# Low parts of the masks' composite weights: a TensorE product and a ScalarE copy in place of a GpSimd subtraction

### What is the reference?

```python
x = x + layernorm(recurrent(layernorm(x)))          # (2, 2048, 256); a complex linear scan over time
x = x + layernorm(experts(layernorm(x)))

# in experts(x), for each of the 8 experts
xe = x + w @ mask_up_W.T                             # w: soft weights of 8 masks per token
gate = silu(fused_linear(xe, gate_W, gate_qa, ...))
up = fused_linear(xe, up_W, up_qa, ...)
out = fused_linear(gate * up, down_W, down_qa, ...)
```

### Which lines change?

The copy in fp32 and GpSimd's subtraction are dropped. ScalarE copies the 48 rows rounded as before (the highs). TensorE then adds to the same bank the product of a negated identity and the rounded rows, so that the bank holds the exact rows less the rounded ones, and ScalarE copies 16 of these rows over (the lows). The bank comes free with that second copy. The negated identity is made once, by ScalarE, at the start. The orders on TensorE and ScalarE are laid out anew around it.

```diff
+            def mask_less_high(n):
+                if n == 0:
+                    pe.wait_ge(minus_ready, 1)
+                pe.wait_ge(mask_high, n + 1)
+                p, c = divmod(n, 2)
+                rows = slice(64 * (p % 2) + 32, 64 * (p % 2) + 48)
+                mm(bank_y[n % 2][:, 0:CHUNK], minus_ident[rows, :], mask_w[rows, p // 2, c * CHUNK:(c + 1) * CHUNK],
+                   False, True).then_inc(mask_rest, 1)
...
-            for n in range(4):
-                mask_mm(n)
+            mask_mm(0)
+            mask_mm(1)
+            for n in (0, 1):
+                mask_less_high(n)
+                mask_mm(n + 2)
             hidden_rows(2)
+            for n in (2, 3):
+                mask_less_high(n)
+                mask_mm(n + 2)
+            hidden_rows(3)
             for n in (4, 5):
-                mask_mm(n)
-            hidden_rows(3)
+                mask_less_high(n)
+                mask_mm(n + 2)
             for n in (6, 7):
-                mask_mm(n)
+                mask_less_high(n)
...
-            def mask_parts(n):
+            def mask_highs(n):
                 p, c = divmod(n, 2)
                 o = 64 * (p % 2)
                 act.wait_ge(mask_full, n + 1)
                 if n == 0:
                     act.wait_ge(mask_zero, 1)
-                wait(act, mask_ready, n - 1)
-                fn(mask_t[n % 2][o + 32:o + 48, :], bank_y[n % 2][o + 32:o + 48, 0:CHUNK], ACT.Copy)
                 fn(mask_w[o:o + 48, p // 2, c * CHUNK:(c + 1) * CHUNK], bank_y[n % 2][o:o + 48, 0:CHUNK], ACT.Copy)\
+                    .then_inc(mask_high, 1)
+
+            def mask_lows(n):
+                p, c = divmod(n, 2)
+                o = 64 * (p % 2) + 32
+                act.wait_ge(mask_rest, n + 1)
+                fn(mask_w[o:o + 16, p // 2, c * CHUNK:(c + 1) * CHUNK], bank_y[n % 2][o:o + 16, 0:CHUNK], ACT.Copy)\
                     .then_inc(mask_done, 1)
...
+            act.wait_ge(ident_in, 16)
+            fn(minus_ident[:, :], ident[:, :], ACT.Copy, scale=-1.0).then_inc(minus_ready, 1)
...
             trig(2)
             for n in (0, 1):
-                mask_parts(n)
+                mask_highs(n)
             square_sine(2)
-            mask_parts(2)
+            mask_lows(0)
             trig(3)
+            mask_lows(1)
             squares(2)
+            mask_highs(2)
             square_sine(3)
-            mask_parts(3)
+            mask_highs(3)
             squares(3)
             set_of("natural_log_exp_and_others")
+            mask_lows(2)
             for i in (2, 3):
                 modulus(i)
+            mask_lows(3)
             root_logarithm(2)
-            mask_parts(4)
+            mask_highs(4)
             root_logarithm(3)
+            mask_highs(5)
             for i in (2, 3):
                 inverse_root(i)
             halves_of(SPLIT_AT[0])
-            for n in range(5, 2 * PAIRS):
-                mask_parts(n)
+            for n in (4, 5):
+                mask_lows(n)
+            for n in (6, 7):
+                mask_highs(n)
+            for n in (6, 7):
+                mask_lows(n)
...
-                tt(dst, mask_t[n % 2][o:o + 16, :], dst.bitcast(F32), ALU.subtract).then_inc(mask_ready, 1)
...
             cross(2)
-            masks_low(range(3), q_ready, 3)
             cross(3)
-            masks_low((3, 4), q_ready, SLABS)
             for i in (2, 3):
                 turned_real(i)
-            masks_low(range(5, 2 * PAIRS), mr_ready, SLABS)
```

More of the change, by code:

```diff
@@ L75, in build @@
         ident, onehot = sb("ident", [P, P]), sb("onehot", [P, E])
+        minus_ident = sb("minus_ident", [P, P], F32R)
         raw = sb("raw", [P, NRAW, 512])
@@ L135, in build @@
         b2 = [tile(acts, 20), tile(late, 27)]
-        mask_t = [tile(late, 15)[:, 0:CHUNK], late[:, 512 * 19 - CHUNK:512 * 19]]
         mask_raw = [tile(late, 20 + i)[:, 0:CHUNK] for i in range(NMASK)]
@@ L203, in build @@
             "wg_full", "wg_ready", "bias_full", "bias_ready", "prep_e", "prep_l", "prep_done", "onehot_done")
-        chunk_hi, chunk_rest, chunk_scaled, mask_full, mask_ready, mask_done, mask_zero = named(
-            "chunk_hi", "chunk_rest", "chunk_scaled", "mask_full", "mask_ready", "mask_done", "mask_zero")
+        chunk_hi, chunk_rest, chunk_scaled, mask_full, mask_high, mask_rest, mask_done, mask_zero, minus_ready = named(
+            "chunk_hi", "chunk_rest", "chunk_scaled", "mask_full", "mask_high", "mask_rest", "mask_done", "mask_zero", "minus_ready")
         var1, rs1_ready, xn_ready, xt_full, xt_ready, gx_full, ga_full, th_ready, tg_ready, sums_ready, step_turned = named(
@@ L460, in mask_mm @@
                         last = mm(bank_y[n % 2][:, at:at + width], mask_l[:, k, p // 2, e, :], weights[:, at:at + width],
-                                  (k, at) == (0, 0), k == KH - 1)
+                                  (k, at) == (0, 0), False)
                 last.then_inc(mask_full, 1)
+            def mask_less_high(n):
[6 more added lines that the diff above has]
+                   False, True).then_inc(mask_rest, 1)
             def out_bias():
@@ L621, in first_low_rank_mask @@
                 pe.wait_ge(st_copied, 2)
-                pe.wait_ge(mask_ready, 2 * PAIRS)
+                pe.wait_ge(mask_done, 2 * PAIRS)
                 low_rank_mask(0, 0)
```

### What does the profiler show before the change?

How to read it: one execution, slowest core, us unless ns; L and a number is a source line. 1 busy time by engine, 2 the same in 40 slices (tenths; PEclk the granted TensorE clock), 3 DMA queues, 4 the chain that set the end, 5 groups by cost and what they waited for, 6 DMA issues and landing times. The chain is left out here.

```text
span 288.9 us, 3002 instructions; the slowest of 8 cores (284.3 to 288.9 us)
## 1 busy us (share of the span) xinstructions
PE 219.4 (76%) x990; PEld 147.0 (51%) x990; DVE 170.9 (59%) x350; ACT 123.7 (43%) x208; POOL 144.4 (50%) x129
## 2 busy tenths in 40 slices
PE   0689621990899840551799799999999999999990
PEld 0643221480877640340656465667566655765690
DVE  0579978999999999999668401630132023203225
ACT  1337666809459820602368361442545154302210
POOL 0130332886824389588647291587285637510312
PEclk9999955796559995558569759999999999999997
DMA  6948000022041420104116035240242020000002
GB/s 137 307 126 265 22 0 0 1 70 68 8 129 49 114 71 1 34 7 130 32 48 143 1 85 148 69 123 2 79 133 68 0 86 0 2 0 0 0 2 73
DMA packets 13905, 19.03 MB, mean 66 GB/s; under 512 B 2241, under 2 KB 12098, under 8 KB 13890
## 3 DMA queue, kind: packets, MB, share of 16 engines
q1 hardware_dynamic: 13170, 18.70, 22.7%
q10 hardware_dynamic: 720, 0.13, 0.5%
HBM read 18.31 MB, written 0.52 MB: 65 GB/s over the span
## 5 line engine op out<-in xcount | busy, mean ns | idle before, releaser
L1032 DVE TENSOR_TENSOR tmp<-tmp,bank_r 128x512 f32<-128x512 f32 (+1 forms) x12 | 8.2, 687 | 50.0 <-ACT tmp L1209 37.9
L386 PE MATMUL bank_yy<-late 128*128 128x128 f32 (+2 forms) x192 | 27.1, 310 | 9.9 <-issue 9.9
L1503 POOL TENSOR_TENSOR hid_lo<-tmp,hid_hi 128x512 fp32r<-128x512 f32 (+1 forms) x15 | 20.3, 1363 | 27.6 <-ACT hid_hi L1209 27.4
L386 PEld LDWEIGHTS bank_yy<-late 128*128 128x128 f32 x192 | 26.9, 227 | 11.6 <-issue 11.6
L1503 POOL TENSOR_TENSOR raw<-raw,gu_hi 128x480 f32<-128x480 f32 x16 | 20.2, 1286 | 11.2 <-ACT gu_hi L1209 11.2
L1209 ACT ACTIVATE hid_hi<-tmp 128x512 fp32r<-128x512 f32 (+1 forms) x15 | 9.3, 632 | 23.3 <-DVE tmp L1040 23.3
L399 PE MATMUL bank_yy<-ident,late 128*128 128x128 f32 x32 | 6.9, 389 | 13.9 <-DVE late L775 13.9
L1503 POOL TENSOR_TENSOR var_eps<-mv,powers 128x2 f32<-128x2 f32 (+1 forms) x10 | 3.4, 336 | 27.9 <-DVE mv L763 27.9
L1209 ACT ACTIVATE late<-bank_yy 16x480 f32<-16x480 f32 (+1 forms) x12 | 8.5, 712 | 18.1 <-POOL mask_w L1503 16.9
L1054 DVE TENSOR_TENSOR lr_d<-bank_d,wrep 128x512 f32<-128x512 f32 x4 | 2.8, 691 | 20.8 <-PE bank_d L386 20.8
L1209 ACT ACTIVATE gu_hi<-raw 128x480 fp32r<-128x480 f32 x16 | 8.9, 594 | 14.2 <-DMA raw<-in_w_gu 14.2
(11 more groups left out here) (318 smaller groups left out, 709.6 us busy)
## 6 DMA issues: line engine op xcount, KB each, us to landing
late<-in_w_gu SPq DMA_DIRECT2D x16, 240.0 KB, 3.5
raw<-in_w_gu SPq DMA_DIRECT2D x16, 240.0 KB, 2.9
late<-in_x SPq DMA_DIRECT2D x4, 512.0 KB, 7.4
raw<-in_w_down SPq DMA_DIRECT2D x4, 256.0 KB, 3.4
raw<-in_w_qb SPq DMA_DIRECT2D x4, 224.0 KB, 2.7
raw<-in_s_qb SPq DMA_DIRECT2D x4, 224.0 KB, 3.2
raw<-in_w_sgu SPq DMA_DIRECT2D x4, 176.0 KB, 3.9
raw<-in_w_dqa SPq DMA_DIRECT2D x4, 160.0 KB, 2.4
```

The costliest lines, as they stand in the source:

```text
L386: return nc.tensor.matmul(out, lhs, rhs, start=start, stop=stop, skip_group_check=True)
L1032: tt(t[0:m, :], t[0:m, :], bank_r[0:m, :], ALU.mult).then_inc(srep_taken, 1)
L1503: return nc.gpsimd.tensor_tensor(out, a, b_, op)
```

### How long did it take before?

| what | value |
|---|---|
| time, median of 3 runs | 291.5 us (290.75 to 292.21) |
| span of the profiled execution, slowest core | 288.9 us |
| TensorE / VectorE / ScalarE / GpSimd busy | 76% / 59% / 43% / 50% |
| sines of slab 3 start on ScalarE | 83.36 us |
| hidden rows of slab 2 on TensorE | 83.57 to 89.33 us |
| moduli of slabs 2 and 3 (logarithms and exponentials) start on ScalarE | 92.11 us |
| bias of the out projection on TensorE, behind all masks | 117.01 us |
| first out projection on TensorE, waits for VectorE | 125.77 us |

### What happened to the run time?

The kernel now needs 1.8% more time.

The changed kernel took 297.02 us (median of 5 runs) beside 292.21 us for the kernel before on the same chip. The ratio is 1.0177 (95% interval 1.0133 to 1.0221), so it is about 5.2 us slower (3.9 to 6.5 us).

The account below looks back on a forecast made before the run. A chain between VectorE and ScalarE was taken to bound the kernel around the change, TensorE from near 145 us. 5.5 us lost, first gain included, less 1.9 us is 3.6 us net: 295.0 us, range 289.5 to 299.5 us.

Parts of the forecast that it names:

- VectorE freed from GpSimd: On VectorE, without GpSimd's subtractions: three phase roundings of the last slab regain about 2.8 us, two tiny state multiplications 1.9 us.
- The start of group 3 and the half clock: TensorE starts mask group 3 near 83.4 us; its 28 records at half clock end near 89.5 us, ScalarE waiting.
- The later waits: ScalarE's low copy of group 2 waits until about 95 us, then 2.3 and 3.2 us more; inverse roots start near 103.
- the sum: Inverse roots move from 97.5 to near 103 us: 5.5 us lost, less 1.9 us later, 3.6 us net, 295.0 us.
- The way to the faster side: TensorE runs group 3 at full clock, records end near 86.7 us, ScalarE hardly waits: about 289.5 us; faster 0.19.
- the limit from near 145 us: TensorE becomes the limit only near 145 us; around the change a chain between VectorE and ScalarE sets the end.

### Why was the prediction right in its direction and short in its size?

**The main cause.** The masks' composite weights are made in eight groups of columns, numbered 0 to 7, while the recurrence of slabs 2 and 3 runs on VectorE and ScalarE. In each group ScalarE now makes a high copy (the rounded rows), TensorE takes it off in the bank, and ScalarE makes a low copy of what is left, where GpSimd subtracted before. GpSimd's part was off the recurrence's chain; its replacement was put on it. ScalarE takes its list in order, and four of its mask copies now wait for TensorE, 7.28 us on the profiled core, between the sines of the last slab (3) and the inverse roots that VectorE waits for. This way took 14.1 us before and 23.5 us after in the median core: 9.4 us lost. On the profiled core it grew by 8.35 us (14.14 to 22.49 us), and the rows account for it: the four waits of 7.28 us, three more mask copies of 0.59 us each with their gaps (seven in place of four), less a wait of 0.70 us for VectorE that fell away. GpSimd's absence gave 2.2 us ahead of the sines and 1.9 us at the state. 9.4 less 4.1 is 5.3 us; 5.2 us were measured (297.02 us, ratio 1.0177). With an interval of 3.9 to 6.5 us on the measured loss, the agreement to a tenth is luck.

Waiting as such was not new. In the kernel before, ScalarE waited for GpSimd even longer, 3.85 and 13.03 us (timeline of the kernel before, ScalarE):

```profile
78.73 0.56 ACT L1209 ACTIVATE late<-bank_yy 16x480 f32<-16x480 f32 x1 [3.85 <-POOL mask_w L1503]
...
115.73 0.56 ACT L1209 ACTIVATE late<-bank_yy 16x480 f32<-16x480 f32 x1 [13.03 <-POOL mask_w L1503]
```

The first stands ahead of sines that were not ready yet, the second behind the inverse roots. So it is mostly the order and not the work: with the same products and copies placed where they were ready, the kernel took 288.66 us, 2.1 us less than the kernel before.

Order has two ends, however. With four of the late mask copies moved behind the inverse roots, these started at 97.7 us in the median core and not at 103.8 us, and still the kernel took 297.14 us. The out projection then waited for the masks and not for VectorE.

**VectorE freed from GpSimd: held.** The prediction said that while GpSimd works on masks, three operations of VectorE on the phases lose 2.8 us and two tiny ones on the state 1.9 us. On the profiled core they gave back 2.7 us (4.02 to 1.34 us) and 1.9 us. With GpSimd's subtractions alone left out of the kernel before, it took 287.40 us, 4.1 us less (ratio 0.9859), and of these operations the last one on the phases took 0.42 us in place of 1.42 us, the second one on the state 0.17 us in place of 1.16 us.

The Trainium skill (SBUF — State Buffer, Who interferes with whom) says that VectorE and GpSimd share one pair of ports, that whichever holds it keeps it for the whole instruction, and that VectorE needs it in its two-port modes or with two inputs from SBUF. The traces agree: 128x6 elements took 1.16 us beside GpSimd's subtractions, and 0.17 us without them. In the kernel before, the two long operations on the state ended at 115.66 and 116.93 us, each 0.02 us behind the end of a subtraction (115.64 and 116.91 us).

**The start of group 3 and the half clock: held.** The prediction said that TensorE, held back by the low copy of group 1 behind the sines, would run the 28 records of group 3 at half clock from about 83.4 to 89.5 us, with ScalarE waiting. They ran from 84.12 to 90.33 us, and ScalarE waited 3.41 us. The clock has a large part in that wait: 28 records took 6.21 us here and 3.31 us later at full clock, so at full clock about 0.5 us of it would be left (an estimate from these two rows). With that one copy moved ahead of the sines the kernel took 294.04 us, 3.2 us less than the changed one.

**The later waits: held in kind, short in size.** The low copy of group 2 was said to wait for the hidden rows until about 95 us, and the inverse roots to start 8 us later, near 103 us. On the profiled core this was 95.59 and 103.65 us, and the 20 and 28 records between, put at 2.3 and 3.2 us, took 2.47 and 3.31 us. But five of the eight cores needed 23.5 us or more from the sines to the inverse roots, and this one 22.5 us. On those five the hidden rows took 6.0 to 6.3 us and not 5.0 us, and the wait for them 2.7 to 3.0 us and not 1.67 us; on two of them the 28 records of group 5 took 3.9 and 4.4 us and not 3.3 us. The clock granted there was lower: 0.56 to 0.65 of full from 88 to 96 us on the five, beside 0.70, and on the two 0.81 and 0.76 from 96 to 104 us, beside 1.00.

**The step that missed: the sum.** The prediction set the expected 103 us against the inverse roots of the one core that it had rows of, at 97.50 us, and so made it 5.5 us lost, 3.6 us net, 295.0 us. That core was a late one: its sines started at 83.4 us, those of the median core at 82.3 us, and the median core's inverse roots at 96.5 us. Between the medians of the cores the inverse roots moved by 7.3 us (between the latest cores by 7.0 us, 98.1 to 105.1). Taking the 1.9 us off gives 5.4 us net, and not 3.6 us. Of the 1.8 us between, 1.0 us is this baseline and 0.8 us the later waits, with the median core's inverse roots at 103.8 us. These are one profiled execution of each kernel, and no run isolates the two.

**The way to the faster side: did not come.** It wanted TensorE at full clock for group 3; the clock stood at half on all 8 cores from 80 to 88 us.

**What stays open.** The prediction had TensorE as the limit from near 145 us. From 145 to 163 us of the kernel before it was busy 15.5 of 18 us, and without a gap only from 163 us; the sum does not use this. On the profiled core the last stage ended 6.3 us later than on that of before, 1.5 us more than it began later; its clock was granted lower at the start of that stage (0.75, before 0.81 in a like stretch). No run isolated that.

### What carries over to other kernels?

When work leaves an engine off the chain for engines that work in order on it, count not its length but what each new instruction waits for at its place in the list, and what stands behind it there. Place a hand-over where its other half is already done, or in a gap in which the engine waits anyway; then look at the second end as well, since mask copies that were moved out of the chain came to end last at the out projection, the next point that needed them all.

### What did the runs show of the hardware that was not expected?

TensorE can stay at half clock (1.2 GHz) through long unbroken work. In the run that moved every waiting mask copy out of the chain (293.64 us), it was busy on the profiled core from 73.2 to 85.05 us without a gap, and the granted clock stood at 0.50 until 84 us. The eight records of hidden rows at the end of that stretch took 6.63 us, 0.83 us each; at full clock, at 102.98 us in the changed kernel, four such records took 1.94 us, 0.49 us each. The cores differ in this: in the same run and the same order of work, two of the eight ran these eight records in 3.70 us, at a granted clock of 1.00. Why is not shown.

In the run with four late copies behind the inverse roots, the 28 records of a group took 6.21 us at 106.9 us and again at 122 us on the slowest core, in a stretch where TensorE and ScalarE took turns; in the changed kernel those of group 5 took 3.31 us at full clock. Group 5 ran at full clock on three other cores of that run too (3.31 us), group 7 at half on all eight. So a chain of round trips that is moved to another stretch can run at half the speed that its rows showed in the old one, and not on every core alike.
